# A gated cross-attention layer: the next batch's scores computed inside this batch's output stage, and batch 0 restaged by slices

### Which function is being tuned?

```python
memory_proj = einsum('bme,de->bmd', memory, W_mem)          # B=4, M=512, E=256, D=512
scores = einsum('bnd,bmd->bnm', x, memory_proj) / sqrt(D)    # N=512
attn = softmax(scores, axis=-1)
memory_context = einsum('bnm,bmd->bnd', attn, memory_proj)
gate_input = concatenate([x, memory_context], axis=-1)
gate = sigmoid(einsum('bnf,df->bnd', gate_input, W_gate) + b_gate)
fused = x + gate * memory_context
return fused * rsqrt(mean(fused**2, axis=-1) + eps) * norm_w
```

### What does the change do?

Scores and softmax of batch b+1 move into batch b: after attend(b) come xw(b+1), tile 0's gate and context of b, scores(b+1), the other tiles of b, then the gate's x part of b+1 with the transposes in its middle. Batch 0 loads the gate's first weight in slices between the slices of x^T (W_mem now comes by ScalarE's queue) and accumulates the x part slice by slice. The multiplication by 1/sum moves from VectorE to ScalarE. `gate_weights` moves ahead of attend(0), and its banks are those of the first two score tiles. All loops are unrolled. In the last batch the gate of tile 3 is computed before the context of tile 2.

TensorE, new order:

```diff
+            def scores(b):
+                pe.wait_ge(ctxt_ready, KE * (b + 1))
+                pe.wait_ge(xw_ready, KE * (b + 1))
+                for n in range(TN):
+                    if n == TN - 1 and b > 0:
+                        pe.wait_ge(v_done, TN * (b - 1) + 1)
...
             def gate_weights():
+                pe.wait_ge(pt_ready, 2)
...
+            for k in range(2):
+                first_xw(k)
+                pe.wait_ge(wg1_ready, k + 1)
+                for n in range(TN):
+                    gate_x_part(n, k)
+            first_xw(2)
+            first_xw(3)
+            pe.wait_ge(wg1_ready, 3)
+            gate_x_part(0, 2)
+            gate_x_part(1, 2)
+            scores(0)
+            gate_x_part(2, 2)
+            gate_x_part(3, 2)
+            pe.wait_ge(wg1_ready, 4)
+            for n in range(TN):
+                last = gate_x_part(n, 3)
+            last.then_inc(xt_used, 1)
+            pe.wait_ge(ident_done, 1)
+            transposes(0)
+            gate_weights()
+
+            for b in range(B):
+                if b == 0:
+                    pe.wait_ge(wgm_ready, KE)
+                attend(b)
+                if b < LAST:
+                    xw(b + 1)
+                    gate_c(b, 0)
+                    context(b, 0)
+                    scores(b + 1)
+                    for n in range(1, TN):
+                        gate_c(b, n)
+                        context(b, n)
+                    for n in range(TN):
+                        if b + 1 == LAST and n == TN - 1:
+                            break
+                        last = gate_x(b + 1, n)
+                        if n == 1:
+                            transposes(b + 1)
+                    if b + 1 < LAST:
+                        last.then_inc(xt_used, 1)
+                else:
+                    gate_x(b, TN - 1)
+                    gate_c(b, 0)
+                    context(b, 0)
+                    gate_c(b, 1)
+                    context(b, 1)
+                    gate_c(b, 2)
+                    gate_c(b, 3)
+                    context(b, 2)
+                    for i in range(TN - 1, len(HALVES)):
+                        context(b, i)
```

ScalarE, batch 0 after the splits of x and the weights, and the last batch (`normalise` is the multiplication by 1/sum):

```diff
+            ctxt(0)
+            xw(0)
+            for n in range(TN):
+                act.wait_ge(wg2_loaded[n // 2], 16)
+                first_part(wg2_hi[:, n, :], wgt_raw[:, KD + n, :], wg2_hi_done)
+                exp(0, n)
+                if n > 0:
+                    normalise(0, n - 1)
+            normalise(0, TN - 1)
+            ctx_parts(0)
+            act.wait_ge(wmt_loaded, 16)
+            for e in range(KE):
+                nc.scalar.activation(wmt_hi[:, e, :], wmt_raw[:, e, :], ACT.Copy, scale=0.5)\
+                    .then_inc(wmt_hi_done, 1)
+            ctxt(1)
+            pt(0)
+            for e in range(KE):
+                act.wait_ge(wgm_done, e + 1)
+                first_part(wgm_hi[:, e, :], wgm_bank[e][:, :], wgm_hi_done)
...
+                else:
+                    tanh(b, 0)
+                    tanh(b, 1)
+                    square(b, 0)
+                    tanh(b, 2)
+                    tanh(b, 3)
+                    square(b, 1)
+                    square(b, 2)
+                    for i in range(TN - 1, len(HALVES)):
+                        square(b, i)
```

VectorE, last batch:

```diff
+                    gate_sum(b, 2)
+                    gate_sum(b, 3)
+                    scaled_rows(b, 0)
+                    gated_context(b, 2)
+                    scaled_rows(b, 1)
+                    for i in range(TN - 1, len(HALVES)):
+                        gated_context(b, i)
+                    for i in range(TN - 1, len(HALVES)):
+                        fuse(b, i)
+                    for i in range(2, len(HALVES)):
+                        scaled_rows(b, i)
```

More of the change, by code:

```diff
@@ L50, in bass_gated_cross_attention @@
     SCALE = float(D) ** -0.5
[L53 to L56, removed]
+    LAST = B - 1
+    assert N == 512 and M == 512 and D == 512 and KE == 2 and TN == 4 and KM == 4
+    WHOLE = [(n, slice(0, D)) for n in range(TN)]
+    HALVES = WHOLE[:-1] + [(TN - 1, slice(0, D // 2)), (TN - 1, slice(D // 2, D))]
     def pieces(b):
-        return LAST_PIECES if isinstance(b, int) and b == B - 1 else TILES
-    assert N == 512 and M == 512 and D == 512 and KE == 2 and TN == 4 and KM == 4
+        return HALVES if b == LAST else WHOLE
     with ExitStack() as stack:
@@ L175, in bass_gated_cross_attention @@
         rows_done = sem("rows_done")
-        stored = [sem(f"stored{i}") for i in range(len(LAST_PIECES))]
+        stored = [sem(f"stored{i}") for i in range(len(HALVES))]
         zero_done = sem("zero_done")
@@ new lines, in load_ctxt, with load_ctx, load_rows @@
+            def load_ctxt(b):
+                sp.wait_ge(ctxt_ready, KE * b)
+                sp.dma_start(ctxt_raw[:, :, :], ctx_t[b]).then_inc(ctxt_loaded, 16)
+            def load_ctx(b):
+                sp.wait_ge(ctx_ready, 2 * b)
+                sp.dma_start(ctx_raw[:, :, :], ctx[b]).then_inc(ctx_loaded, 16)
+            def load_rows(b):
+                if b:
+                    for i in range(TN):
+                        sp.wait_ge(stored[i], 16 * b)
+                sp.dma_start(rows[:, :, :], x[b].rearrange("(t p) d -> p t d", p=P)).then_inc(x_loaded, 16)
@@ L206, in _ @@
             sp.dma_start(normw[:, :], norm_w.partition_broadcast(P)).then_inc(normw_loaded, 16)
[L208 to L225, removed]
@@ L226, in _ @@
-            store_rows(B - 1)
+            for b in range(B):
+                load_rows(b)
+                if b > 0 and b + 1 < B:
+                    load_ctxt(b + 1)
+                if b + 1 < B:
+                    load_ctx(b + 1)
+                if b + 2 < B:
+                    load_xt(b + 2)
+                store_rows(b, 0)
+                for i in range(1, len(pieces(b))):
+                    store_rows(b, i)
             for i in range(TN):
@@ L263, in finish_rows @@
[L263 to L278, removed]
+                nc.gpsimd.tensor_tensor(rows[:, n, cols], z[:, n, cols], rows[:, n, cols], ALU.add)\
+                    .then_inc(fused_done, 1)
@@ new lines, in root @@
+            def root(b, i):
+                n, cols = pieces(b)[i]
+                pool.wait_ge(mean_done, TN * b + i + 1)
+                before = eps[:, :]
+                if cols.start > 0:
+                    pool.wait_ge(eps_done, TN * b + i)
+                    before = mean_eps[:, i - 1:i]
+                nc.gpsimd.tensor_tensor(mean_eps[:, i:i + 1], mean_sq[:, i:i + 1], before, ALU.add)\
+                    .then_inc(eps_done, 1)
+                if cols.stop == D:
+                    pool.wait_ge(eps_done, TN * b + i + 1)
+                    nc.gpsimd.tensor_tensor(rstd[:, n:n + 1], mean_eps[:, i:i + 1], minus_half[:, :],
+                                            ALU.pow).then_inc(rstd_done, 1)
@@ L283, in _ @@
                 pool.wait_ge(wg2_hi_done, k + 1)
-                remainder(wg2_lo[:, k, :], wgt_raw[:, KD + k, :], wg2_hi[:, k, :], wg2_ready, 1)
+                remainder(wg2_lo[:, k, :], wgt_raw[:, KD + k, :], wg2_hi[:, k, :], wg2_ready)
             remainders_of_ctx(0)
+            remainders_of_ctxt(1)
             pool.wait_ge(consts_done, 2)
[L288 to L295, removed]
@@ L296, in _ @@
-            finish_rows(B - 1)
+            for b in range(B):
+                pool.wait_ge(x_loaded, 16 * (b + 1))
+                fuse(b, 0)
+                root(b, 0)
+                if b + 1 < B:
+                    remainders_of_ctx(b + 1)
+                for i in range(1, TN - 1):
+                    fuse(b, i)
+                    root(b, i)
+                if b < LAST:
+                    fuse(b, TN - 1)
+                for i in range(TN - 1, len(pieces(b))):
+                    root(b, i)
+                if b + 2 < B:
+                    remainders_of_ctxt(b + 2)
@@ L313, in ctx_first_parts @@
[L313 to L324, removed]
-                        .then_inc(ctxt_hi_done, 1)
+                first_part(wm_hi[:, k, :], wm_raw[:, k, :], wm_hi_done)
@@ L358, in softmax, with pt @@
+            def pt(b):
                 for n in range(TN):
                     act.wait_ge(pt_done, TN * b + n + 1)
[L360 to L367 removed]
@@ L369, in c_first_parts @@
-            def c_first_parts(b):
-                for e in range(KE):
-                    act.wait_ge(ct_done, KE * b + e + 1)
-                    nc.scalar.activation(ct_hi[:, e, :], ct_bank[e][:, :], ACT.Copy).then_inc(ct_hi_done, 1)
-            def epilogue(b):
-                tanh(b, 0)
-                tanh(b, 1)
-                square(b, 0)
-                tanh(b, 2)
-                square(b, 1)
-                tanh(b, 3)
-                square(b, 2)
-                for i in range(3, len(pieces(b))):
-                    square(b, i)
@@ new lines, in tanh, with square @@
+            def tanh(b, n):
```

(227 more changed lines are left out.)

366 lines of the change are left out of this document (144 added, 222 removed).

### What does the profiler show before the change?

One profiled execution on the slowest core, in us unless ns is written; L12 is line 12 of the kernel. 1 busy time (PEld: TensorE's weight loads), 2 busy tenths in 40 slices (PEclk: granted clock), 3 DMA queues, 4 the chain that ended last, 5 costly groups with the idle time before them and its releaser, 6 DMA issues.

```text
span 180.4 us, 2303 instructions
## 1 busy us (share of the span) xinstructions
PE 169.7 (94%) x774; PEld 138.5 (77%) x774; DVE 90.3 (50%) x154; ACT 77.6 (43%) x161; POOL 74.0 (41%) x85
## 2 busy tenths in 40 slices
PE   7689998999999999999999999999999999999950
PEld 2458887888888888888888888888888888888840
DVE  0564499225468275402667285212676384213683
ACT  2568378730354144463452154463554062212550
POOL 1005078993286000198694000298693000000682
PEclk9999999999999999999999999999999999999997
DMA  4999960300004396000004594000015420000014
GB/s 135 259 394 413 390 273 0 116 0 0 0 5 172 89 385 285 0 4 0 0 0 174 148 423 184 0 0 0 0 39 191 161 78 0 0 0 0 2 58 174
DMA packets 8167, 20.54 MB, mean 114 GB/s; under 512 B 736, under 2 KB 1248, under 8 KB 7776
## 3 DMA queue, kind: packets, MB, share of 16 engines
q1 hardware_dynamic: 8160, 20.45, 30.8%
HBM read 16.25 MB, written 4.19 MB: 113 GB/s over the span
## 4 chain that ended last, share of the span: by engine, by line
PE 85%; DVE 5%; DMA 4%; SPq 2%; issue 1%; ACT 1%; POOL 1%; POOLq 0%; DVEq 0%
PE work L401 16%; PE work L402 16%; PE work L400 16%; PE gate L400 12%; PE gate L402 12%; PE gate L401 12%; DMA wgt_raw<-w_gate_t_dram 4%; PE work L467 3%; DVE prob L592 3%; DVE neg_max L585 1%; SPq L191 1%; SPq L194 1%; POOL mean_eps L273 1%; DVE wg_lo L571 0%; ACT wg_hi L308 0%
## 5 line engine op out<-in xcount | busy, mean ns | idle before, releaser
L260 POOL TENSOR_TENSOR rows<-v,rows 128x512 f32<-128x512 f32 x12 | 15.5, 1293 | 41.3 <-DVE v L604 41.2
L242 POOL TENSOR_TENSOR ctxt_lo<-ctxt_raw,ctxt_hi 128x512 fp32r<-128x512 f32 x8 | 10.7, 1354 | 50.9 <-ACT ctxt_hi L324 37.6
L400 PE MATMUL gate<-wg_hi,xt_hi 128*128 128x512 f32 x64 | 25.7, 402 | 0.1
L402 PE MATMUL gate<-wg_hi,xt_lo 128*128 128x512 f32 x64 | 25.0, 391 | 0.0
L401 PE MATMUL gate<-wg_lo,xt_hi 128*128 128x512 f32 x64 | 24.9, 390 | 0.0
L333 ACT ACTIVATE z<-z 128x512 f32<-128x512 f32 x16 | 10.1, 632 | 26.7 <-DVE z L597 26.7
L352 ACT ACTIVATE prob<-work,neg_max 128x512 f32<-128x512 f32 x16 | 11.0, 688 | 22.4 <-DVE neg_max L585 22.2
L571 DVE TENSOR_TENSOR ct_lo<-work,ct_hi 128x512 fp32r<-128x512 f32 x8 | 5.5, 692 | 25.3 <-ACT ct_hi L372 25.3
L585 DVE TENSOR_REDUCE neg_max<-work 128x1 f32<-128x512 f32 x16 | 11.0, 690 | 13.2 <-PE work L402 12.8
L571 DVE TENSOR_TENSOR pt_lo<-work,pt_hi 128x512 fp32r<-128x512 f32 x16 | 10.2, 683 | 11.7 <-ACT pt_hi L360 11.7
L604 DVE SCALAR_TENSOR_TENSOR v<-z,work 128x512 f32<-128x512 f32 (+1 forms) x17 | 11.1, 656 | 8.8 <-ACT z L333 8.5
(11 more groups left out here) (81 smaller groups left out, 379.9 us busy)
## 6 DMA issues: line engine op xcount, KB each, us to landing
rows<-x_dram SPq DMA_DIRECT2D x4, 1024.0 KB, 5.5
out_dram<-rows SPq DMA_DIRECT2D x15, 256.0 KB, 2.1
xt_raw<-x_t_dram SPq DMA_DIRECT2D x3, 1024.0 KB, 7.1
wgt_raw<-w_gate_t_dram SPq DMA_DIRECT2D x4, 512.0 KB, 9.2
ctxt_raw<-ctx_t_dram SPq DMA_DIRECT2D x4, 512.0 KB, 8.4
ctx_raw<-ctx_dram SPq DMA_DIRECT2D x4, 512.0 KB, 8.5
xt_raw<-x_t_dram SPq DMA_DIRECT2D x4, 256.0 KB, 4.6
wmt_raw<-w_mem_t_dram SPq DMA_DIRECT2D x1, 512.0 KB, 11.0
```

Source lines behind the costliest of these rows:

```text
L242: nc.gpsimd.tensor_tensor(lo, raw, hi.bitcast(F32), ALU.subtract).then_inc(ready, slices)
L260: nc.gpsimd.tensor_tensor(rows[:, n, cols], v[:, n % 2, cols], rows[:, n, cols], ALU.add)\
L400: nc.tensor.matmul(bank, w_hi, m_hi, start=start, stop=False)
L402: return nc.tensor.matmul(bank, w_lo, m_hi, start=False, stop=stop)
```

### How long did it take before?

| what | us |
|---|---|
| median of 3 runs (lowest to highest) | 182.19 (181.96 to 182.32) |
| span of the profiled execution | 180.4 |
| TensorE busy | 169.7 (94%) |
| VectorE, ScalarE, GpSimd busy | 90.3, 77.6, 74.0 |
| TensorE idle in the head, waiting for the rounded W_mem | 2.2 in 3 waits |
| TensorE idle, transposes waiting for the normalised probabilities | 0.6 |
| one tanh of a tile, ScalarE | 0.632 |
| one fused add of a tile, GpSimd | 1.293 |
| one final scaling of a tile, VectorE | 0.714 |

### Did it help?

The kernel now needs 11.3% more time.

The changed kernel took 202.83 us (median; 202.48 to 206.48) against 182.19 us before, a ratio of 1.113 with a 95% interval of 1.106 to 1.120: slower by 20.6 us. The profiled execution took 204.92 us with a span of 203.1 us; before, the span was 180.4 us.

What follows compares the result with a forecast made beforehand. TensorE was taken to bound the kernel. 182.2 us plus 3.1 for the head (gaps of 5.7 against 2.6 gained) and 1.4 for the end gave 186.7; predicted 186.6 us, range 184.6 to 188.4, chance of slower 0.88.

Steps and rivals of the forecast that it cites:

- no new wait: Batches 1 to 3: each bank is read out before its next writer arrives, so nothing is lost there; no us counted.
- The head: Start of batch 0: gaps of 5.7 us against 2.6 us of filled waits, a loss of 3.1 us.
- the transposed tiles: Batch 0: the weight product waits until two transposed tiles are split, at 33.6 us; TensorE idles 3.6 us.
- the split of the weight product: Batch 0, ahead of attend: TensorE waits 1.45 us more for this split.
- that of xw: Batch 0: xw ends near 16.7 us and scores wait about 0.65 us for its split.
- The end: Last batch, after the last matmul, which begins 6.6 us before the span's end: a loss of 1.4 us.
- three reasons: End: tile 1's square follows tile 3's tanh, VectorE scales tile 1 before tile 3, GpSimd adds tile 2 after tile 1's root.
- The gain: Batch 0: the slice-wise x part fills about 2.6 us of TensorE waits, 2.0 around the W_mem splits, 0.6 at the transposes.
- that part of the forecast: Between 100 and 140 us TensorE is busy for all 40.00 us, so moving the next scores can give nothing there.

### Why the forecast had the direction right and the size wrong

The forecast said slower, 186.6 us, and the time was 202.83. Point by point:

**The main cause: a load that nobody was thought to wait for (14.4 of 22.7 us in the profiles, forecast 0).** The step that failed is the sentence that batches 1 to 3 bring no new wait "since each bank is read out before its next writer arrives". Its reason looks at PSUM banks, not at the inputs' loads. In the new program ScalarE rounds the ctx^T of the batch after next before it rounds the next x^T. That ctx^T is issued behind the previous batch's last store and behind 1 MB of x rows. ScalarE stood 11.0 and 10.5 us at it, TensorE stood 4.0 and 3.6 us, and twice 0.7 us more. Both orders stand in the kernel before too, but there the load was issued 12.7 us ahead of its use; in the changed one it is issued 4.2 us after ScalarE could use it, since the use came a batch earlier and the stores ahead of the load later. Rounding ctx^T behind ct instead, and nothing else, gave 190.02 us and brought the middle stage (from the end of the head to the last matmul) back to 136.0 us, the value before. Issuing that load ahead of the rows, with ScalarE's order untouched, gave 190.88 us. So the late load together with its early use is the cause, and neither VectorE's added remainders nor the unrolled loops are, as both were still there at 136.0 us.

**The clock, a term missing from every part of the sum (4.3 of these 14.4 us).** Behind the second wait of each pair, matmuls started 0.43 us apart instead of 0.23; the granted clock was 0.50 between 96 and 101 us, the lower of its two levels (1.2 and 2.4 GHz), and 1.00 from 60 us to the wait. Counted from the starts, 14 distances between matmuls behind the first pair and 6 behind the second took 8.8 us instead of 4.5, so the low clock cost 4.3 us. The other 10.1 us are the 9.1 us of waiting and what stopping and restarting costs around it. (The expectation of 5.4 us had put all that the waits did not explain down to the clock.) Putting 17 matmuls of zeros in the longer wait of each pair gave 199.60 us, kept the granted clock at 1.00, and made the middle stage 4.6 us shorter with more work in it; about 4 us of that are the clock's. By the medians, 3.2 us came back. The Trainium skill (TensorE: Matmul & The Clock Gate, "What's actually happening") says that "the default state is throttled, and activity releases the throttle"; the fillers agree with that.

**The head: 3.1 us forecast, 6.8 measured.** The waits themselves came out near: 3.2 us for the transposed tiles (forecast 3.6), 1.4 for the split of the weight product (1.45), 0.5 for that of xw (0.65). For the first of them both sides were late: ScalarE began the first exp at 23.23 us, where the forecast had 20.95 (and the rows of the kernel before 20.85), and TensorE began its transposes only at 30.47, where the forecast had them end near 30.0. Missing were 0.75 us of a later first matmul (6.19 us instead of 5.44; why was not taken apart), and twice a stretch of matmuls 0.43 us apart. One of them, behind the 3.2 us wait, cost 1.6 us and has a granted clock of 0.50. The other, in the first 3 us of batch 0, cost 1.7 us against the usual distance, but there the clock's row reads 1.00, so that it is the clock is argued from the distance alone. Even at full pace not all of it would have been gained: two of the other executions started at the short distance, waited 0.7 and 0.2 us for the gate's weights instead, and reached the weight product 0.6 and 1.05 us sooner. Rounding batch 0's transposed tiles first gave 198.70 us, 4.1 us less: 2.5 us of waiting and the low clock behind it.

**The end: 1.4 us forecast, 1.5 measured.** The size was right. The forecast took 6.6 us from the beginning of the last matmul to the span's end before; that is 6.9 us, and the 1.4 us do not hang on it. The forecast gave three reasons. With two of them undone, the square of tile 1 behind the tanh of tile 3 and the scaling of tile 1 ahead of tile 3 (and tile 3's gate back behind tile 2's context), on top of both mended orders, the end was 7.6 us, against 8.4 changed and 6.9 before, so only half of its cause is shown, and in the times the gain of 0.5 us is within the noise.

**The gain: 2.6 us of early waits filled.** Batch 0's slice-wise x part did remove the waits around W_mem behind the first matmul and that at the transposes, but what stood against it was larger. With both orders of ScalarE mended the kernel took 186.36 us, 1.8% above the kernel before beside it: nothing was to be gained in the middle, where TensorE was already busy for 40.00 of 40.00 us, and that part of the forecast held. The head is 2.8 us longer than before.

The range (184.6 to 188.4) failed with the first three points: with the waits at the load gone and all else as changed, 190.02 us still lies above it. The kernel with both orders mended lies in it, but that is not the kernel of the forecast, which counted the wait for the transposed tiles in. The sum gives 186.7, not 186.6; that changes nothing.

### What carries over to other kernels?

When work moves across iterations, follow the loads too: for each engine list the loads it waits for in program order, and for each load what stands ahead of it in its queue, and compare the time of its issue with the time at which its first user is free. An order that was harmless before can stop an engine once the use moves earlier or the stores move later; a store at the end of one iteration can then hold up an input of the next that has been on the chip for long. Put the rounding of an operand whose load is late behind everything that can go without it. Where TensorE is at 100% in a stage, an overlap can gain nothing there, and a wait of some microseconds can cost more than its length (here 9.1 us of waiting, 14.4 us lost, 4.3 of them by the low clock behind it). Not each wait did: the clock stayed full behind that of 1.4 us.

### What did the runs show of the hardware that was not expected?

- VectorE's subtraction of two SBUF operands (128 x 512) took 0.68 us, and up to 1.77 us beside GpSimd. In the changed kernel the four remainders of x^T took 3.72 us while GpSimd worked on ctx^T (first view), and 2.50 us where ScalarE rounded ctx^T later and GpSimd was idle at that time (second view):

```profile
92.08 2.96 POOL L240 TENSOR_TENSOR ctxt_lo<-ctxt_raw,ctxt_hi 128x512 fp32r<-128x512 f32 x2 [10.79 <-ACT ctxt_hi L302]
...
93.08 3.72 DVE L612 TENSOR_TENSOR xt_lo<-xt_raw,xt_hi 128x512 fp32r<-128x512 f32 x4 [11.00 <-ACT xt_hi L302]
```

```profile
84.61 2.50 DVE L612 TENSOR_TENSOR xt_lo<-xt_raw,xt_hi 128x512 fp32r<-128x512 f32 x4 [3.17 <-ACT xt_hi L302]
```

The second, 0.73 us wait at xw falls in this stretch. The Trainium skill (SBUF — State Buffer, "SBUF: two separate sides") has the two engines share a port pair that a VectorE operation with two SBUF inputs and a GpSimd operation hold exclusively; the two durations agree.

- The same start gave different paces. In the first 10 us the distance of the first matmuls was 0.43 us in some executions and 0.23 in others of kernels with the same program there, and the head of three kernels with that same program ended at 43.3, 43.7 and 44.0 us, that of the changed kernel at 44.3. The record of the granted clock did not always follow: between 6 and 9 us it reads 1.00 in the changed kernel, whose matmuls were 0.43 us apart, and 0.72 in the kernel with both orders mended, which fell to that distance at the same place.
